# A graph network layer: the three degree products of a block stand on partitions 0, 32 and 64

### Which function is being tuned?

```python
deg = segment_sum(ones, dst)
for t in range(2):
    m = concat([h[src], h[dst]]) @ W_msg[t].T + b_msg[t]
    agg = segment_sum(m, dst)
    gi = agg @ W_ih[t].T + b_ih[t]        # ir, iz, inn
    gh = h @ W_hh[t].T + b_hh[t]          # hr, hz, hn
    r, z = sigmoid(ir + hr), sigmoid(iz + hz)
    n = tanh(inn + r * hn)
    h = where(deg > 0, (1 - z) * n + z * h, h)
return layernorm(x + h)
```

### What was edited?

`degl` and `WB` grow from 6 partitions to 96 and 70. The same six degree rows are loaded by three DMAs to partitions 0, 32 and 64 (before: two DMAs, one for each of the degree's parts, to partitions 0 to 5). The bias rows are computed on 70 partitions in place of 6, with `sel` choosing the split part on the rows of each group and zeroed elsewhere. Each of the three degree products reads a row group of its own.

```diff
+GROUPS = 3
+BR = (GROUPS - 1) * 32 + 6
...
-        degl = [sb(f"degl{k}", [6, SLOTS], BF16) for k in range(3)]
+        degl = [sb(f"degl{k}", [GROUPS * 32, SLOTS], BF16) for k in range(3)]
...
-        WB = [sb(f"WB{t}", [6, 3 * P], BF16) for t in range(2)]
+        WB = [sb(f"WB{t}", [BR, 3 * P], BF16) for t in range(2)]
...
-        bm_rep = [over_h1(2 * 6).rearrange("p (c r) -> p c r", c=2) for _ in range(2)]
+        bm_rep = [over_h1(2 * BR).rearrange("p (c r) -> p c r", c=2) for _ in range(2)]
...
+        def group(i):
+            return slice(32 * i, 32 * i + 6)
...
-                for r in (1, 2):
-                    sp.dma_start(degl[d][3 * (r - 1):3 * r, :],
-                                 rows_d[r:r + 1, cols(b)].broadcast_to([3, SLOTS])).then_inc(degl_in[d], 16)
+                for i in range(GROUPS):
+                    sp.dma_start(degl[d][32 * i:32 * i + 6, :],
+                                 bass.AP(rows_d.tensor, EP + b * SLOTS, [[EP, 2], [0, 3], [1, SLOTS]]))\
+                      .then_inc(degl_in[d], 16)
...
-                    last = nc.tensor.matmul(to[0:6, 0:3 * P], bm_rep[t][:, c, :], wihT[t][:, c, :],
+                    last = nc.tensor.matmul(to[0:BR, 0:3 * P], bm_rep[t][:, c, :], wihT[t][:, c, :],
...
-                pe.wait_ge(degl_in[d], (g // 3 + 1) * 32)
+                pe.wait_ge(degl_in[d], (g // 3 + 1) * 16 * GROUPS)
...
-                nc.tensor.matmul(psR[:, :], WB[t][:, r_], degl[d][:, :], start=False, stop=True).then_inc(r_done, 1)
+                nc.tensor.matmul(psR[:, :], WB[t][group(0), r_], degl[d][group(0), :], start=False, stop=True).then_inc(r_done, 1)
...
-                nc.tensor.matmul(psI[:, :], WB[t][:, n_], degl[d][:, :], start=True, stop=False)
+                nc.tensor.matmul(psI[:, :], WB[t][group(1), n_], degl[d][group(1), :], start=True, stop=False)
...
-                nc.tensor.matmul(psZ[:, :], WB[t][:, z_], degl[d][:, :], start=True, stop=False)
+                nc.tensor.matmul(psZ[:, :], WB[t][group(2), z_], degl[d][group(2), :], start=True, stop=False)
...
+            nc.vector.memset(sel[0:BR, :], 0.0)
...
-            link(nc.vector.tensor_tensor(sel[0:6, 0:3], ident[0:6, 0:3], ident[0:6, 3:6], ALU.add))
+            for i in range(GROUPS):
+                one = ident[group(i), 32 * i:32 * i + 6]
+                last = nc.vector.tensor_tensor(sel[group(i), 0:3], one[:, 0:3], one[:, 3:6], ALU.add)
+            link(last)
...
```

More of the change, by code:

```diff
@@ L904, in _ @@
                     last = nc.vector.tensor_copy(bm_rep[t][:, c, :],
-                                                 bcol[:, 2 * t + c:2 * t + c + 1].broadcast_to([P, 6]))
+                                                 bcol[:, 2 * t + c:2 * t + c + 1].broadcast_to([P, BR]))
             last.then_inc(bm_ready, 1)
@@ L950, in bias_rows @@
                 if t == 1:
-                    take(bias_f[0:6, :], psV[0:6, 0:3 * P], n)
+                    take(bias_f[0:BR, :], psV[0:BR, 0:3 * P], n)
                 dve.wait_ge(w_taken, n)
@@ L954, in bias_rows @@
                 for k in range(3):
-                    link(nc.vector.tensor_copy(part[k][0:6, :], rem[0:6, :]))
+                    link(nc.vector.tensor_copy(part[k][0:BR, :], rem[0:BR, :]))
                     if k < 2:
-                        link(nc.vector.tensor_tensor(rest[k][0:6, :], rem[0:6, :], part[k][0:6, :], ALU.subtract))
+                        link(nc.vector.tensor_tensor(rest[k][0:BR, :], rem[0:BR, :], part[k][0:BR, :], ALU.subtract))
                         rem = rest[k]
[L959 to L965, removed]
+                link(nc.vector.tensor_scalar(pick[0][0:BR, :], part[0][0:BR, :], sel[0:BR, 0:1], None, ALU.mult))
+                link(nc.vector.scalar_tensor_tensor(out=pick[1][0:BR, :], in0=part[1][0:BR, :], scalar=sel[0:BR, 1:2],
+                                                    in1=pick[0][0:BR, :], op0=ALU.mult, op1=ALU.add))
+                return nc.vector.scalar_tensor_tensor(out=WB[t][:, :], in0=part[2][0:BR, :], scalar=sel[0:BR, 2:3],
+                                                      in1=pick[1][0:BR, :], op0=ALU.mult, op1=ALU.add)
+            take(bias_f[0:BR, :], psR[0:BR, 0:3 * P], 3)
             for t in range(2):
```

### What does the profiler show before the change?

One profiled execution on the slowest core, in us unless ns is written; L12 is line 12 of the kernel. 1 busy time (PEld: TensorE's weight loads), 2 busy tenths in 40 slices (PEclk: granted clock), 3 DMA queues, 4 the chain that ended last, 5 costly groups with the idle time before them and its releaser, 6 DMA issues.

```text
span 1109.7 us, 15479 instructions
## 1 busy us (share of the span) xinstructions
PE 1037.3 (93%) x3895; PEld 503.4 (45%) x3895; DVE 866.7 (78%) x2172; ACT 763.0 (69%) x1904; POOL 790.9 (71%) x791
## 2 busy tenths in 40 slices
PE   4899999999999999999959899999999999999990
PEld 2444454445454454544424444444544454454440
DVE  4889988888878888788847887777877877878862
ACT  1396887999988999889957765555556555554331
POOL 6777777777777777775027377777777777777775
PEclk9899999999999999999979999999999999999995
DMA  6799899999999999999867544344334434333310
GB/s 208 240 313 362 286 311 340 314 375 347 318 341 320 362 348 337 323 331 349 294 225 226 168 125 114 115 128 120 116 119 122 116 118 126 117 112 100 104 53 30
DMA packets 125229, 246.04 MB, mean 222 GB/s; under 512 B 25742, under 2 KB 62521, under 8 KB 125140
## 3 DMA queue, kind: packets, MB, share of 16 engines
q1 hardware_dynamic: 96820, 193.47, 50.7%
q0 software_dynamic: 25088, 49.87, 15.3%
q10 hardware_dynamic: 3232, 1.72, 0.6%
HBM read 143.64 MB, written 102.88 MB: 222 GB/s over the span
## 4 chain that ended last, share of the span: by engine, by line
PE 50%; ACT 20%; DVE 18%; issue 7%; DMA 3%; POOL 1%; SPq 1%; ACTq 0%; DVEq 0%; POOLq 0%
ACT lnbuf L771 11%; PE psN L598 5%; DVE st L881 4%; PE psI L599 4%; PE psI L600 4%; PE psR L581 4%; PE psR L583 4%; PE psZ L603 4%; PE psR L585 4%; PE psZ L605 4%; PE psZ L604 4%; PE psV L633 2%; PE psS L558 2%; ACT psV L793 2%; PE psH L619 2%
## 5 line engine op out<-in xcount | busy, mean ns | idle before, releaser
L771 ACT ACTIVATE lnbuf<-lnbuf,small 128x128 f32<-128x128 f32 (+1 forms) x784 | 321.7, 488 | 13.8 <-DVE small L1038 13.7
L445 POOL DMA_INDIRECT srcbuf<-h_rows,pos x196 | 193.1, 985 | 113.2 <-DMA h_rows<-rows 53.7
L477 POOL DMA_INDIRECT out_rows<-h,idx x196 | 201.1, 1026 | 75.6 <-issue 52.5
L445 POOL DMA_INDIRECT dstbuf<-in_x,idx x192 | 194.8, 1015 | 58.5 <-issue 57.0
L445 POOL DMA_INDIRECT srcbuf<-in_x,idx x192 | 192.5, 1003 | 60.0 <-issue 57.0
L757 ACT ACTIVATE rn<-rn,bias 128x512 f32<-128x512 f32 x98 | 70.7, 722 | 127.6 <-DVE rn L1001 127.2
L881 DVE BATCH_NORM_STATS2 st<-lnbuf 128x6 f32<-128x256 f32 x392 | 148.1, 419 | 1.9 <-DMA lnbuf<-in_x 1.8
L745 ACT ACTIVATE rn<-psR,bias 128x512 f32<-128x512 f32 x98 | 66.7, 681 | 93.4 <-PE psR L589 78.1
L977 DVE TENSOR_TENSOR_SCAN aT<-same,aT,psS 128x512 f32<-128x512 bf16 x96 | 122.1, 1272 | 1.8 <-PE psS L558 1.8
L752 ACT ACTIVATE zz<-psZ,bias 128x512 f32<-128x512 f32 x98 | 66.5, 679 | 69.1 <-PE psZ L605 69.1
L1015 DVE TENSOR_TENSOR dd<-zz,dd 128x512 f32<-128x512 f32 x98 | 67.4, 688 | 55.0 <-ACT zz L752 54.9
(11 more groups left out here) (189 smaller groups left out, 1827.2 us busy)
## 6 DMA issues: line engine op xcount, KB each, us to landing
lnbuf<-in_x SPq DMA_DIRECT2D x97, 512.0 KB, 7.4
out_rows<-lnbuf SPq DMA_DIRECT2D x97, 512.0 KB, 6.6
same<-rows_d SPq DMA_DIRECT2D x98, 128.0 KB
deg_rep<-deg_d SPq DMA_DIRECT2D x98, 128.0 KB
h_rows<-srcbuf SPq DMA_DIRECT2D x49, 256.0 KB
xd_spill<-dstbuf SPq DMA_DIRECT2D x49, 256.0 KB, 5.2
h_rows<-rows SPq DMA_DIRECT2D x49, 256.0 KB
dstbuf<-xd_spill SPq DMA_DIRECT2D x49, 256.0 KB, 2.7
```

The source lines that it names most:

```text
L445: nc.gpsimd.indirect_dma_start(out=buf[:, tcol(t)], out_offset=None, in_=rows_of, in_offset=bass.IndirectOffsetOnAxis(ap=index(t), axis=0) ...
L477: nc.gpsimd.indirect_dma_start(out=out, out_offset=bass.IndirectOffsetOnAxis(ap=idx[:, 2, c:c + 1], axis=0), in_=h1[:, tcol(c)], in_offset ...
L771: last = nc.scalar.activation(lnbuf[s % LN_RING][0:n, r, :], lnbuf[s % LN_RING][0:n, r, :], ACT.Identity, bias=small[v][0:n, 4, c:c + 1], ...
```

### What were the times without the change?

| | before |
|---|---|
| median of 3 runs | 1114.9 us (1113.62 to 1116.94) |
| profiled execution, own time | 1111.45 us |
| profiled execution, span | 1109.7 us |
| granted TensorE clock, mean | 0.974 |
| TensorE busy | 1037.3 us (93%) |
| VectorE busy | 866.7 us (78%) |
| GpSimd busy | 790.9 us (71%) |
| ScalarE busy | 763.0 us (69%) |
| weight loads busy | 503.4 us (45%) |
| chain that ended last | TensorE 50%, ScalarE 20%, VectorE 18% |

### What happened to the run time?

New time over old: 1.0123, so slower.

The change made the kernel slower: 1128.82 us (median of 4 runs, 1126.22 to 1132.64) against 1115.53 us of the kernel before in the same runs, a ratio of 1.0123 with a 95% interval of 1.0090 to 1.0156. The profiled execution took 1128.49 us, its span is 1126.7 us (before: 1109.7 us), at a mean granted clock of 0.964 (before: 0.974).

What follows compares the result with a forecast made beforehand. The prediction took TensorE to bound layer 2 outright, with several engines finishing close together in layer 1. It summed 1114.9 - 20 (layer 2) - 5 (layer 1) + 2 (load and setup) = 1092 us, range 1081 to 1107 us.

Steps and rivals of the forecast that it cites:

- the three products run side by side: In each block, three degree products in separate row groups overlap; psN follows the first by 0.31 us, not 0.75.
- the term of 0.40 us: Saving counted per block of the second layer, from up to 0.44 us, allowing for starts some hundredths apart; 49 blocks.
- TensorE bounds layer 2 outright: Second layer, 720 to 1070 us: TensorE busy all 350.00 us, other engines and DMAs below; about 20 us saved.
- the 20 us saved there: Second layer: 49 blocks at 0.40 us, about 20 us, all on the path.
- layer 1 would give a quarter of the 0.44 us a block: First layer: psZ's product waits for ScalarE, DMAs and ScalarE nearly full; 0.1 us a block, 5 us gained.
- the third load and the setup cost 1 to 2 us: Per block a third small DMA and sync-queue issue, plus three or four short VectorE setup operations: together 1 to 2 us.
- The rival that the prediction named: Products stay in sequence, each row-group change costing 0.09 us, two times in 49 blocks: about 1124 us; slower overall given 0.09.

### Why was the prediction wrong?

The forecast was 1092 us, a gain of 2%; the kernel took 1128.82 us, 1.2% more than before. The main cause is GpSimd. In layer 2 it issues eight indirect DMAs per block (four gathers of rows for a later block, four scatters of finished rows), which take 10.28 us when nothing disturbs them, and TensorE's block had been 10.25 us. Shortened to 9.82 us, TensorE only runs into GpSimd; besides, the shifted pace made GpSimd's DMAs meet VectorE's operations more often, which slowed GpSimd to 11.0 to 11.6 us a block between blocks 60 and 77 (numbered 0 to 97 through both layers). With most of these meetings taken away the changed kernel took 1113.76 us, no more than the kernel before. A smaller part, some 6 us by a run of its own, is the dearer loads of the degrees.

**That the three products run side by side** was right. They started within 0.01 us of each other, the next matmul (psN) came 0.32 us after the first in place of 0.75, and the block shrank from 10.25 to 9.82 us. With 0.43 us the term of 0.40 us was sized well.

**That TensorE bounds layer 2 outright, with GpSimd below it**, and that the 20 us saved there lie all on the path, was the step that failed. TensorE did set the pace before the change, but GpSimd was as good as full beside it. GpSimd's busy time, 268.30 of 350.00 us, was taken for slack. Its timeline in the kernel before, over one block (L445 are the gathers, L477 the scatters):

```profile
796.53 0.99 POOL L445 DMA_INDIRECT srcbuf<-h_rows,pos  x1 [0.30 <-issue]
797.82 0.97 POOL L445 DMA_INDIRECT srcbuf<-h_rows,pos  x1 [0.30 <-ACT h L833]
799.10 0.94 POOL L445 DMA_INDIRECT srcbuf<-h_rows,pos  x1 [0.30 <-issue]
800.35 0.95 POOL L445 DMA_INDIRECT srcbuf<-h_rows,pos  x1 [0.30 <-issue]
801.60 1.02 POOL L477 DMA_INDIRECT out_rows<-h,idx  x1 [0.30 <-issue]
802.92 1.00 POOL L477 DMA_INDIRECT out_rows<-h,idx  x1 [0.30 <-PE psS L558]
804.23 0.98 POOL L477 DMA_INDIRECT out_rows<-h,idx  x1 [0.30 <-issue]
805.51 0.98 POOL L477 DMA_INDIRECT out_rows<-h,idx  x1 [0.30 <-issue]
806.80 0.99 POOL L445 DMA_INDIRECT srcbuf<-h_rows,pos  x1 [0.30 <-issue]
```

Each instruction is followed by 0.30 us that belongs to it, whatever is named as the releaser, and the block's eight end after 10.27 us. With 269 such gaps of 0.30 us, 80.7 us, the busy 268.30 us become 349.0 of 350. Two engines were full, and only one was shortened. What hid GpSimd's limit is the lead of the gathers: in the kernel before, the last issue for the rows of block 60 ended 23.7 us before TensorE took them. After the change the lead shrank from 22.6 us at block 60 to 1.6 us at block 75, and from there TensorE waited, 10.46 us a block. With one of the eight DMAs left out (a quarter of the final rows is not written), the changed kernel kept 9.82 us a block and took 1100.67 us, 10.9 us less than the kernel before with the same cut (1111.53 us).

**Why slower, and not merely the same.** The prediction had no term for GpSimd getting slower. An indirect DMA takes 0.94 to 1.02 us, but about 1.4 us when it starts with most of a VectorE operation with two SBUF operands still to run. Before, both engines repeated after nearly the same time (10.28 and 10.25 us), and the DMAs kept falling into the same places, mostly harmless ones: 17 of 314 took over 1.06 us between 650 and 1060 us. At 9.82 us the two slid past each other, and 51 of 304 did. That the places were harmless was luck: in the kernel before with one scatter fewer, where TensorE also repeats after 10.25 us, 59 of 279 took over 1.06 us, at no cost because GpSimd had slack. When three of the four large VectorE operations of this kind read one operand from PSUM in place of SBUF, the changed kernel took 1113.76 us, the same as the kernel before (ratio 1.0001, 0.9990 to 1.0012), and the kernel before did not change by the same edit (1.0010, 0.9994 to 1.0027).

**That layer 1 would give a quarter of the 0.44 us a block**, 5 us, was wrong as well. With the row groups alone and the loads as before, layer 1 took 525.5 us from block 0 to block 48, against 526.6; three profiled kernels without the overlap and with the same loads took 525.8 to 527.5 us, so no gain can be told from their spread. The chain of waits of the kernel before, 130 to 560 us, had shown who sets that layer's pace:

```profile
by line: ACT lnbuf L771 25.7%; issue 13.3%; DVE st L881 9.8%; ACT psV L793 5.4%; DMA lnbuf<-in_x 4.2%; ACT rn L745 3.9%; ACT rn L757 3.6%; DVE rn L1001 3.4%; DVE rn L995 3.3%; ACT above L785 3.3%; DVE small L1032 2.9%; DVE small L1030 2.7%;
```

It runs over the layer norm and the gates on ScalarE and VectorE, not over a matmul. Part of what the overlap saved on TensorE came back there as waiting. TensorE's wait for ScalarE ahead of the product for psZ (us in total, times, longest), 130 to 560 us, in the kernel before and then with the row groups alone:

```profile
PE psZ L595 <- ACT zz L752: 9.3, 11, 1.3
```

```profile
PE psZ L604 <- ACT zz L761: 16.3, 15, 2.5
```

The forecast had named this wait and took three quarters of the gain off for it and the nearly full engines; as far as can be told, all of it went.

**That the third load and the setup cost 1 to 2 us** was too little. The loads alone, with the products one behind the other, made the kernel 0.58% slower (1120.42 us, ratio 1.0040 to 1.0076), some 6 us. The four profiled kernels with the two short loads need 525.5 to 527.5 us for layer 1, the four with the three long ones 528.8 to 534.0. The count of the DMAs was seen, their length was not: each new load, with six rows from a source of three dimensions, holds the sync queue for 587 ns, an old one for 274. In the chain of waits of the kernel after, 130 to 560 us, the issues of these loads hold 2.9%, some 12 us, and they are not among the largest parts of that chain before; this points to the queue's time, ahead of the layer norm's tiles. What part the additional traffic has was not taken apart.

**The rival that the prediction named**, that the products stay in sequence and each change of row group costs 0.09 us, did not occur. Its 1124 us lies near the outcome by chance.

### What carries over to other kernels?

Before an engine is shortened, look for the next one that is full, and count the fixed gap behind each of its instructions as work: an engine at 77% busy can be at its limit. A lead in buffered data hides a second limit as long as it lasts, so compare the paces of producer and consumer, not their waits. And a change of pace shifts which instructions meet: two engines that can block one another may run undisturbed for a whole stretch only because of where in each other's repetition they happen to fall.

### What did the runs show of the hardware?

- An indirect DMA of 128 rows of 512 bytes holds GpSimd for 0.94 to 1.02 us when it meets nothing, and for 0.30 us more behind it that counts as idle; eight took 10.27 us.
- An indirect DMA that GpSimd issues is lengthened by the rest, less some 0.1 us, of the VectorE operation with two SBUF operands in which it starts: 1.45 us with 0.59 us of it left, 1.32 us with 0.48 left, and no more than the usual 0.94 to 1.02 us with 0.1 us or less. The exception is a DMA that starts almost together with the operation: eleven in the profiled kernels, begun up to 0.04 us after it, took 0.94 to 1.02 us, and there the VectorE operation took 0.72 to 0.76 us in place of 0.67 to 0.69 (in the changed kernel at 1029.64 us: 0.94 and 0.73); others begun 0.03 us or more after it were lengthened. It does not matter whether the VectorE operation computes in f32 alone or reads uint16 (`dhT<-deg_rep,h`: 1.48 us with 0.62 us left). With one operand in PSUM there is no such effect: 0.94 us with 0.66 us left.
- The issue of a small DMA on the sync queue went from 274 to 587 ns when its source pattern had one dimension more (two rows, three times each) and it covered six partitions in place of three.
